# The first mixes of tiles 4 to 31 fetched through DRAM ahead of the large transfers

### What does this kernel compute?

```python
x = x + einsum('bct,bcd->bdt', x, L0_weights[itok_B_1_198])          # first mix
x = x + attention(x, Wq, Wk, Wv, Wo, k_blocks, v_blocks, tables, kv_lens)
#   q, k, v = projections of x; rms norm; rotary; k, v written to blocks at pos
#   window of 128 keys per query; softmax; values; projection by Wo
x = x + einsum('bct,bcd->bdt', x, L2_weights[itok_B_0_7])            # second mix
x = x + einsum('bct,bcd->bdt', x, L3_weights[itok_B_0_7]) + bias     # third mix
```

### Which lines change?

GpSimd gathers the whole mixes (`xmix`, 512 KB) first, then the rows of tiles 0 to 3 directly; tiles 4 to 31 come through DRAM. SyncE's store and load for them move ahead of x's tiles 8 to 31. The item blocks are gathered in slots 3 and 4 in place of 1 and 2, after the wait for the mixes in slot 3; ScalarE issues the zero fill in slot 3, after the same mixes.

```diff
-DIRECT = [(0, 1), (1, 2), (2, 4), (4, 8), (8, 16)]
-EARLY = 16
+DIRECT = [(0, 1), (1, 2), (2, 4)]
+EARLY = 4
...
             sp.dma_start(xall[:, 2:8, :], xv[:, 2:8, :]).then_inc(s_x[1], 16)
+            sp.wait_ge(s_mixg[0], 16)
+            sp.dma_start(d_w[0], xmix[:, :]).then_inc(s_mixd[0], 16)
+            sp.wait_ge(s_mixd[0], 16)
+            sp.dma_start(wc[:, EARLY:NT, :], mixv[0][:, EARLY:NT, :]).then_inc(s_mix[0], 16)
             sp.dma_start(xall[:, 8:NT // 2, :], xv[:, 8:NT // 2, :]).then_inc(s_x[2], 16)
             for k in range(2):
                 sp.wait_ge(s_itemg[k], 16)
                 sp.dma_start(newv[2 * k], items[:, k]).then_inc(s_items, 16)
-            sp.wait_ge(s_mixg[0], 16)
-            sp.dma_start(d_w[0], xmix[:, :]).then_inc(s_mixd[0], 16)
-            sp.wait_ge(s_mixd[0], 16)
-            sp.dma_start(wc[:, EARLY:NT, :], mixv[0][:, EARLY:NT, :]).then_inc(s_mix[0], 16)
             sp.dma_start(xall[:, NT // 2:NT, :], xv[:, NT // 2:NT, :]).then_inc(s_x[3], 16)
...
+            pool.wait_ge(s_cho, 16)
+            pool.indirect_dma_start(out=xmix[:, :], out_offset=None, in_=w0.rearrange("n c d -> n (c d)"),
+                                    in_offset=bass.IndirectOffsetOnAxis(ap=con_i, axis=0),
+                                    bounds_check=w0.shape[0] - 1, oob_is_err=False).then_inc(s_mixg[0], 16)
             pool.wait_ge(s_mixr, 1)
             mix_rows(0)
             mix_rows(1)
...
                 k = s + 1
-                if k == 4 or k == 8:
-                    first_mix(3 if k == 4 else 4)
-                    pool.wait_ge(s_eye, 4 if k == 4 else 5)
                 if k == EARLY:
                     pool.wait_ge(s_mix[0], 16)
                     add_eye(EARLY, NT)
...
-            mix_rows(3)
             first_mix(2)
             pool.wait_ge(s_eye, 3)
             for s in range(1, NT + 7):
                 a_slot(s)
-                if s == 1:
+                if s == 3:
                     pool.wait_ge(s_tab, 16)
-                if s <= 2:
-                    item_blocks(s - 1)
-                if s == 3:
-                    mix_rows(4)
-                if s == 4:
-                    pool.wait_ge(s_cho, 16)
-                    pool.indirect_dma_start(out=xmix[:, :], ...
+                if s == 3 or s == 4:
+                    item_blocks(s - 3)
+                if s == 5:
                     pool.indirect_dma_start(out=biasg, ...
...
-            act.wait_ge(s_zero, 1)
-            act.dma_start(newv[1]..., zeros...).then_inc(s_items, 16)
             distance(0)
...
+                if s == 3:
+                    act.wait_ge(s_zero, 1)
+                    act.wait_ge(s_mix[0], 16)
+                    act.dma_start(newv[1]..., zeros...).then_inc(s_items, 16)
```

More of the change, by code:

```diff
@@ L422, in _ @@
                 a_slot(s)
-                if s == 1:
+                if s == 3:
                     pool.wait_ge(s_tab, 16)
-                if s <= 2:
-                    item_blocks(s - 1)
-                if s == 3:
-                    mix_rows(4)
-                if s == 4:
-                    pool.wait_ge(s_cho, 16)
-                    pool.indirect_dma_start(out=xmix[:, :], out_offset=None, in_=w0.rearrange("n c d -> n (c d)"),
-                                            in_offset=bass.IndirectOffsetOnAxis(ap=con_i, axis=0),
-                                            bounds_check=w0.shape[0] - 1, oob_is_err=False).then_inc(s_mixg[0], 16)
+                if s == 3 or s == 4:
+                    item_blocks(s - 3)
+                if s == 5:
                     pool.indirect_dma_start(out=biasg, out_offset=None, in_=bias,
@@ L718, in _ @@
             a.copy(wsubj[:, 3].rearrange("c s d -> c (s d)"), ps[6][0:T, 0:SUBJ * T]).then_inc(s_w23s, 1)
-            act.wait_ge(s_zero, 1)
-            act.dma_start(newv[1].rearrange("b (o e) -> b o e", o=BLOCK), zeros.unsqueeze(1).broadcast_to([P, BLOCK, ROW])).then_inc(s_items, 16)
             distance(0)
@@ L756, in _ @@
                     a.copy(item_row, ps[7][:, 0:B * NI]).then_inc(s_row_ready, 1)
+                if s == 3:
+                    act.wait_ge(s_zero, 1)
+                    act.wait_ge(s_mix[0], 16)
+                    act.dma_start(newv[1].rearrange("b (o e) -> b o e", o=BLOCK), zeros.unsqueeze(1).broadcast_to([P, BLOCK, ROW])).then_inc(s_items, 16)
                 for n in ((2 * s, 2 * s + 1) if s < 4 else (s + 4,)):
```

### Where does the old version spend its time?

The page is one execution under the profiler, slowest core; times in us unless marked ns, Lnnn a source line. Parts: engine busy times, 40 slices in busy tenths (PEclk is TensorE's granted clock), DMA queues, the critical chain, the costliest instruction groups (busy, mean ns, idle before and its releaser), DMA issues.

```text
span 422.2 us, 16021 instructions
## 1 busy us (share of the span) xinstructions
PE 365.4 (87%) x6026; PEld 240.3 (57%) x6026; DVE 288.0 (68%) x1022; ACT 244.5 (58%) x912; POOL 223.2 (53%) x259
## 2 busy tenths in 40 slices
PE   0796898999998887998889898999889879998985
PEld 0353464656544355766656575666666656766763
DVE  5748999989997057576647476667566747676772
ACT  3546685778751275565737456757465737566551
POOL 4886447548854636664636545655474636552000
PEclk9998998999998969899969899999899989999997
DMA  7999583302321596877666646676666655665200
GB/s 219 290 353 368 240 261 122 79 32 59 89 66 60 124 155 141 183 177 172 148 146 140 161 119 152 156 178 152 150 134 168 162 137 122 173 156 133 77 29 26
DMA packets 69692, 63.46 MB, mean 150 GB/s; under 512 B 26651, under 2 KB 61771, under 8 KB 69104
## 3 DMA queue, kind: packets, MB, share of 16 engines
q0 software_dynamic: 21120, 31.90, 29.3%
q1 hardware_dynamic: 45712, 27.19, 24.3%
q10 hardware_dynamic: 2784, 3.35, 2.4%
HBM read 58.03 MB, written 15.76 MB: 175 GB/s over the span
## 4 chain that ended last, share of the span: by engine, by line
PE 53%; issue 7%; DMA 5%; SPq 2%; DVE 1%; POOL 0%; ACT 0%; POOLq 0%; DVEq 0%
PE banks L922 14%; PE banks L938 9%; PE banks L954 9%; PE banks L913 8%; PE banks L903 7%; PE banks L947 4%; PE banks L960 3%; DMA win<-fresh,widx 2%; DMA work<-win 2%; SPq L310 2%; DVE work L682 1%; DMA fresh<-work,toki 1%; POOL fresh L394 0%; DVE work L620 0%; POOL win L358 0%
## 5 line engine op out<-in xcount | busy, mean ns | idle before, releaser
L772 ACT ACTIVATE work<-work 128x176 f32<-128x176 f32 x256 | 109.6, 433 | 0.7 <-issue 0.4
L682 DVE COPY work<-banks 96x1024 f32<-96x1024 f32 x64 | 77.9, 1218 | 28.6 <-PE banks L922 27.4
L358 POOL DMA_INDIRECT win<-cache,widx x64 | 67.9, 1062 | 34.1 <-issue 24.4
L764 ACT COPY work<-banks 128x352 f32<-128x352 f32 x64 | 28.5, 445 | 93.1 <-PE banks L903 93.0
L651 DVE CUSTOM_DVE_ANT_0 work<-banks,masks 128x176 f32<-128x176 f32 x256 | 71.2, 333 | 12.1 <-PE banks L913 12.0
L365 POOL DMA_INDIRECT win<-fresh,widx x64 | 66.4, 1038 | 21.6 <-issue 21.3
L922 PE MATMUL banks<-cst,work 128*96 128x128 f32 x512 | 71.8, 286 | 0.0
L867 PE MATMUL banks<-wqkv_sb,work 128*128 128x512 f32 x128 | 64.6, 630 | 0.0
L922 PEld LDWEIGHTS banks<-cst,work 128*96 128x96 f32 x512 | 56.9, 131 | 3.7 <-issue 0.7
L938 PE MATMUL banks<-work 96*32 96x64 f32 x2048 | 41.0, 223 | 17.1 <-issue 14.5
L350 POOL TENSOR_TENSOR work<-mix,cst 128x128 f32<-128x128 f32 x32 | 12.6, 392 | 80.0 <-PE banks L960 79.9
(11 more groups left out here) (137 smaller groups left out, 535.6 us busy)
## 6 DMA issues: line engine op xcount, KB each, us to landing
work<-win SPq DMA_DIRECT2D x256, 48.0 KB
fresh<-win SPq DMA_DIRECT2D x2, 2048.0 KB, 10.9
out<-work SPq DMA_DIRECT2D x32, 128.0 KB
fresh<-qt ACTq DMA_DIRECT2D x1, 2048.0 KB, 7.8
xall<-x SPq DMA_DIRECT2D x1, 2048.0 KB, 11.6
xall<-x SPq DMA_DIRECT2D x1, 1024.0 KB, 11.3
d_w<-xmix SPq DMA_DIRECT2D x2, 512.0 KB, 3.7
win<-cache,widx POOLq DMA_INDIRECT x64
```

Of the source, the lines that this page charges most:

```text
L358: pool.indirect_dma_start(out=win[0:WP, r].rearrange("p o e -> p (o e)"), out_offset=None, in_=partv[0], in_offset=bass.IndirectOffsetOnAx ...
L682: v.tensor_copy(pts[0:PR, (j // GSZ) % 2, j % GSZ].rearrange("p (r k) -> p r k", r=2), pspt[0:PR]).then_inc(s_pc, 1)
L772: e = a.activation(p, p, ACT.Exp, bias=nmax[u % SRING][:, g:g + 1], scale=-1.0, accum_out=rsum[n % 2][:, G * h + g:G * h + g + 1])
```

### How long did it take before?

| what | us |
|---|---|
| time, median of 3 (418.83 to 426.47) | 424.67 |
| profiled execution, its time | 424.0 |
| its span | 422.2 |
| TensorE busy | 365.4 (87%) |
| VectorE / ScalarE / GpSimd busy | 288.0 / 244.5 / 223.2 |
| TensorE busy in 10 to 20, 20 to 30, 30 to 40, 40 to 50 us | 7.64, 8.60, 6.30, 8.56 |
| TensorE busy in 90 to 100, 100 to 110, 110 to 120 us | 10.00 each |
| DMA busy share in 20 to 30, 30 to 40, 40 to 50 us | 0.91, 1.00, 0.80 |
| TensorE idle before the first mix's matmuls, until GpSimd | 12.9, in 5 waits |

### What happened to the run time?

Change in run time: +2.9%.

The changed kernel takes 434.54 us (432.63 to 436.93, four executions), the kernel before 424.43 in the same comparison (418.83 to 426.47). The ratio is 1.029, interval 1.017 to 1.041. The kernel is slower, though the interval leaves open whether by more than 2%, and it is outside the predicted range of 417 to 431.

What follows compares the result with a forecast made beforehand. The prediction took GpSimd's stops in the first stage to hold back TensorE, nearly full from 70 us on. A later scatter (+1.5 us) and a shorter second stop (-2) summed to no change: 424 us, 417 to 431.

Steps and rivals of the forecast that it cites:

- first scatter 2 to 3 us late: First stage: new rows scattered at 51 to 52 us instead of 48.53; about 1 given back, entering the sum as +1.5.
- second stop: GpSimd's wait until 65.22 us for the combined mixes' store; x and that store come some 6 us sooner, -2 in the sum.
- The mixes come by 25 us and tile 4 starts near 28: First stage: whole mixes gathered from near 5 us (11.5), stored (3.7), loaded (some 5), so item gathers start near 28, not 21.55.
- The prize: First stage: what GpSimd's stops cost TensorE reaches the end; removed are twelve gathers of about 1.3 us and tile 8's wait.
- From the first item gather to the first scatter 23 us: First stage: the old 27 us, in full DMA, less the second part of x and the small gathers, taken as 23.
- The way to a slower result that the prediction named: Early round trip held up by x and weights, tiles 9 on 8 us late: 433 us, slower by 2%; slower had 0.13.

### Why was the prediction wrong?

The prediction said no change (424 us), as the sum of a first scatter 2 to 3 us late and a second stop that shrinks. Measured: 434.5.

- **The mixes come by 25 us and tile 4 starts near 28.** They came sooner: they were there at 21.4, and tile 4 was expanded at 23.64 (in the kernel before at 24.79).
- **GpSimd's stop for the combined mixes shrinks, and with TensorE's backlog that gives back about 2 us.** The stop shrank, from 5.74 to 0.30 us. TensorE had sat idle 1.96 us behind it before. But the clock granted to TensorE after its new 15.2 us stop (1.2 GHz, a projection in 3.62 us instead of 1.88) cost some of that, so 11.4 us at the scatter became 10.3 at the second stage, 1.1 us less. The line of TensorE behind the old stop:

```profile
66.97 0.70 PE L851 MATMUL banks<-xall,work 128*128 128x256 f32 x2 [1.96 <-POOL work L350]
```

- **The prize.** The 12.9 us that TensorE was said to lose to GpSimd before the change add up two kinds of wait: its matmuls waited 5.7 us, and the other 7.2 are waits of its weight loads, partly in the same time. And GpSimd's 6.36 us stop at tile 8 left TensorE idle for only 1.44 us.
- **From the first item gather to the first scatter 23 us, so the scatter 2 to 3 us late.** This step failed: it was 35.6 us (24.36 to 59.96), and the scatter was 11.4 us late. The prediction took the old 27 us and subtracted what now went ahead; it left out what now stood in the same time. The zero fill had been moved from 14.80 to 30.67 us, and the last 2 MB of x from 52.68 to 40.91, both into the stretch between gather and scatter. The prediction even counted x's earlier start as a gain, at the second stop, without charging it here.
- **The way to a slower result that the prediction named, 433 us with the items landing near 58,** is close in both numbers, but by luck: it wanted the mixes' early round trip through DRAM held up, and that was fast. Its load took 4.8 us while the zero fill and the item gathers waited behind it; with those two started early again it took 20.3.

**The main cause.** The new k and v rows can be scattered only when two item stores and the zero fill have landed, and the change makes all of that wait for the mixes, then lets x in beside it. TensorE stops for 15.2 us at tile 9 in a stretch where the DMA engines are full. The bytes say where the time went. In the first 22 us the DMA engines moved 258 GB/s before and 204 after (5.7 and 4.5 MB). By the first scatter they had moved 14.8 MB before and 17.7 after, of which 2.1 are the last part of x; the mixes' store and load add 1.0, and twelve gathers fewer take a little back. So after 22 us 9.1 MB stood ahead of the scatter before and 13.2 after, at nearly the same rate (344 and 349 GB/s): 4.1 MB more, which is 11.8 us; measured 11.4. This is an account and not a test, as bytes over rate is the length of a stretch by definition; what it adds is that the rate was no lower. The table by stretches, to the first scatter, of the kernel before and of the kernel after:

```profile
0.00:22.00 22.00, 8.23 (x32) 4.63 (x33) 13.79 (x42) 10.07 (x25) 13.79 (x23) 1.00 0.83 258
22.00:48.50 26.50, 21.37 (x73) 11.05 (x72) 18.49 (x52) 15.63 (x48) 16.10 (x20) 0.94 0.90 344
```

```profile
0.00:22.00 22.00, 8.52 (x36) 5.24 (x37) 13.14 (x41) 9.43 (x24) 10.79 (x21) 1.00 0.77 204
22.00:60.00 38.00, 19.87 (x77) 10.80 (x76) 26.38 (x73) 18.63 (x58) 8.88 (x10) 0.83 0.93 349
```

No one of the moved transfers is the cause by itself. In the changed kernel, the zero fill put back early, the last of x held until the blocks were filled, or the item gathers put back early, each brought the first scatter from 59.96 to 55.6 or 55.7 us, and the zero fill left late but written in 8 KB pieces brought it to 54.66. With the zero fill and the gathers both early the wait for the blocks vanished, but the mixes' load took 20.3 us instead of 4.8, TensorE stopped 11.8 us at tile 4, and the second stage still began at 148.9 us, against 144.7. In these runs early mixes and early blocks were to be had one or the other: both need the same DMA engines.

Left open: with the zero fill alone put back, the kernel took 431.8 us although its second stage began 5 us sooner than in the changed kernel; its second stage was 280.3 us long, where the other profiled executions had 270.2 to 277.5. The same matmuls kept TensorE busy for 246.1 us there at a granted clock of 0.93, and for 241.7 in the shortest, at 0.96, which is a part of the difference; why the clock differed isn't known. The ratios against the kernel before (1.036 with the zero fill put back, 1.029 with the gathers too) are also larger than the 5.3 and 4.2 us at the start of the second stage would give, so those two moments don't account for the whole time of these kernels. Larger pieces for the mixes' load weren't tried.

### What carries over to other kernels?

When a change reorders transfers in a stretch where the DMA engines are full, list the bytes that must have landed before each gate, old and new, and divide by the rate of the rows; a transfer that is moved out of one wait is moved into another. Look at the sizes of the pieces as well as at the order: here each transfer in small pieces that ran beside one in large pieces got the smaller share of the bytes, so such a transfer wants a quiet stretch or larger pieces. Where several transfers count up one semaphore, take the landings from the bytes of each queue and not from the landing that the profile gives for the issue. And before pricing an engine's stop, look at how long the busiest engine sat idle behind it.

### What did the runs show of the hardware?

In these traces what a queue got went more by pieces than by bytes (a piece is one packet of the profile). Two queues with 1 KB pieces moved 939 pieces each in 5 us. While GpSimd's gathers ran, a load in 128-byte pieces moved 138 pieces beside 140 of 16 KB. The zero fill in 1 KB pieces got three for each 16 KB piece of the stores (358 to 113), and in 8 KB pieces nearly one for one (91 to 100), which nearly tripled its rate. The Trainium skill, "DMA: Bandwidth & Descriptors", section "Queues, rings and completion order", says that each DMA engine goes round its queues packet by packet, and that such a packet can hold several descriptors. The even counts here agree with such turns; the three to one shows that the turns of two queues needn't hold equally many pieces, and no run here shows how many they hold.

Full engines can move few bytes. While the mixes' load in pieces of 128 bytes (448 KB in 4.8 us) and a part of x were on their way in the changed kernel, from 17.0 to 21.5 us, the DMA share was 0.99 but the rate 164 GB/s, where from 22 us on it was 349 at a share of 0.93. So the share of busy time alone doesn't say that a stretch is well used.
